# Token loads ahead of the router's weights, and the first product's copy ahead of the routing keys

### What is the reference?

```python
# x = x + tanh(g_xattn) * attention(layernorm(x), ctx, ctx)
weights = softmax(einsum('bkgsd,bktd->bkgst', qh, kh) / scale)   # 32 query heads, 8 key heads, head size 16
out = einsum('bkgst,bktd->bkgsd', weights, vh)
# x = x + tanh(g_ffn) * ffn(layernorm(x))
probs = softmax(x @ Wr)                       # 32 experts
topw, topi = top_k(probs, 4)
shared = silu(x @ Wsg) * (x @ Wsu) @ Wsd      # shared expert
shared = shared * sigmoid(x @ Wse)
# each expert takes its first 64 tokens, in token order
ye = einsum('ecf,efh->ech', silu(xe @ Wg) * (xe @ Wu), Wd)
out = shared.at[tok].add(ye[sel, posc] * w)
```

### What was edited?

On the issuing queue, the loads of the router's weights and of the two gates are issued after the loads of the first two sequences. VectorE's wait for the tanh of the gates and TensorE's wait for the router's weights move to their first use. In the first tile, ScalarE copies the first product first, then keys banks 0 and 1; the two exponentials come after the second copy of chunk 0, and keys banks 2 and 3 after its first SiLU.

```diff
@@ -253,11 +253,12 @@
 
             @block.sync
             def _(sp):
-                sp.dma_start(wr[:, :, 0:NE], Wr.rearrange("(k p) e -> p k e", p=128)).then_inc(wr_in, 16)
-                sp.dma_start(wr[:, :, NE:NE + 1], Wse.rearrange("(k p) e -> p k e", p=128),
-                             allow_slow_non_contiguous=True).then_inc(wr_in, 16)
-                sp.dma_start(gx[:, :], g_xattn.rearrange("(a n) -> a n", a=1).to_broadcast([128, 1])).then_inc(g_in, 16)
-                sp.dma_start(gf[:, :], g_ffn.rearrange("(a n) -> a n", a=1).to_broadcast([128, 1])).then_inc(g_in, 16)
+                def load_weights():
+                    sp.dma_start(wr[:, :, 0:NE], Wr.rearrange("(k p) e -> p k e", p=128)).then_inc(wr_in, 16)
+                    sp.dma_start(wr[:, :, NE:NE + 1], Wse.rearrange("(k p) e -> p k e", p=128),
+                                 allow_slow_non_contiguous=True).then_inc(wr_in, 16)
+                    sp.dma_start(gx[:, :], g_xattn.rearrange("(a n) -> a n", a=1).to_broadcast([128, 1])).then_inc(g_in, 16)
+                    sp.dma_start(gf[:, :], g_ffn.rearrange("(a n) -> a n", a=1).to_broadcast([128, 1])).then_inc(g_in, 16)
 
                 def load_in(b):
                     wait(sp, qraw_done, b.n - 1)
@@ -269,6 +270,7 @@
                     if isinstance(B.n, int) and B.n == 0:
                         load_in(B)
                         load_in(B + 1)
+                        load_weights()
                         load_in(B + 2)
                     for c in range(NC):
                         b, h = (B - 1, 1) if c == 0 else (B, 0)
@@ -516,7 +518,6 @@
                 chain.wait(dve)
                 nc.vector.memset(ks[:, :, 0:1], 1.0).then_inc(pads, 1)
                 dve.wait_ge(id0, 3)
-                dve.wait_ge(tanh_done, 2)
 
                 def stats(source, st):
 
@@ -568,6 +569,8 @@
                     for c in range(NC):
                         if c == 2 and (B - 2).ok:
                             b = B - 2
+                            if isinstance(b.n, int) and b.n == 0:
+                                dve.wait_ge(tanh_done, 2)
                             dve.wait_ge(ot_done, 2 * b.n + 2)
                             dve.wait_ge(xres_in[b.par], 16 * (b.half + 1))
                             wait(dve, x2_out[b.par], 16 * b.half)
@@ -636,7 +639,6 @@
             @block.tensor
             def _(pe):
                 pe.wait_ge(consts, 1)
-                pe.wait_ge(wr_in, 32)
                 pe.wait_ge(pads, 8)
                 mm, tr = nc.tensor.matmul, nc.tensor.transpose
 
@@ -713,6 +715,8 @@
                         if c == 2 and (B - 4).ok:
 
                             b = B - 4
+                            if isinstance(b.n, int) and b.n == 0:
+                                pe.wait_ge(wr_in, 32)
                             pe.wait_ge(xnT_done, b.n + 1)
                             pe.wait_ge(ot_done, 2 * b.n + 6 if (b + 2).ok else 2 * NB)
                             wait(pe, lg_done, b.n)
@@ -1121,31 +1125,43 @@
                         wait(act, acc_mm, TB * T.n)
                     nc.scalar.activation(hh[:, f, :], act_g, ACT.Copy).then_inc(hh_done, 1)
 
+                def copy_keys(T, f, qs):
+
+                    if T.at(0, 0) and f == 0:
+                        act.wait_ge(key_mm, 1)
+                        for q in qs:
+                            bank = (acc[:, 0, :], acc[:, 1, :], p_x[:, :], p_y[:, :])[q]
+                            nc.scalar.activation(keys[:, 512 * q:512 * q + 512], bank, ACT.Copy).then_inc(key_done, 1)
+
+                def exponents(T, f):
+
+                    if T.at(0, 0) and f == 0:
+                        act.wait_ge(dv_done, 1)
+                        nc.scalar.activation(route[:, :, TOPK:2 * TOPK], dv[:, :, :], ACT.Exp).then_inc(ew_done, 1)
+                        nc.scalar.activation(ez, zc, ACT.Exp, scale=-1.0).then_inc(ew_done, 1)
+
                 def body(T, pair, adds):
                     if T.at(0, 0):
                         split_x(0, first_block)
-                        act.wait_ge(key_mm, 1)
-                        for q, bank in enumerate((acc[:, 0, :], acc[:, 1, :], p_x[:, :], p_y[:, :])):
-                            nc.scalar.activation(keys[:, 512 * q:512 * q + 512], bank, ACT.Copy).then_inc(key_done, 1)
-                        act.wait_ge(dv_done, 1)
-                        nc.scalar.activation(route[:, :, TOPK:2 * TOPK], dv[:, :, :], ACT.Exp).then_inc(ew_done, 1)
-                        nc.scalar.activation(ez, zc, ACT.Exp, scale=-1.0).then_inc(ew_done, 1)
                     for f in range(T.nf):
                         s = T.step + f
                         act.wait_ge(p1_mm, s + 1)
                         wait(act, c22_done, s)
                         nc.scalar.activation(term[:, :], p_a[:, (T.flip + f) % 2, 0:HT], ACT.Copy).then_inc(p1_done, 1)
+                        copy_keys(T, f, (0, 1))
                         if f > 0:
                             silu(T, f - 1, 1)
                         act.wait_ge(x16_mm, s + 1)
                         wait(act, c12_done, s)
                         nc.scalar.activation(sum16, p_a[:, (T.flip + f) % 2, 0:HT], ACT.Copy).then_inc(x16_done, 1)
+                        exponents(T, f)
                         act.wait_ge(p5_mm, s + 1)
                         act.wait_ge(c11_done, s + 1)
                         nc.scalar.activation(term[:, :], p_c[:, 0:HT], ACT.Copy).then_inc(p5_done, 1)
                         if f > 0:
                             high(T, f - 1)
                         silu(T, f, 0)
+                        copy_keys(T, f, (2, 3))
                         if T.at(0, 0) and f < 3:
                             for j in range(2 * f, min(2 * f + 2, NF[0])):
                                 down_high(j)
```

### Where does the old version spend its time?

One profiled execution on the slowest core, in us unless ns is written; L12 is line 12 of the kernel. 1 busy time (PEld: TensorE's weight loads), 2 busy tenths in 40 slices (PEclk: granted clock), 3 DMA queues, 4 the chain that ended last, 5 costly groups with the idle time before them and its releaser, 6 DMA issues. The chain is left out here.

```text
span 2274.2 us, 53961 instructions
## 1 busy us (share of the span) xinstructions
PE 2192.4 (96%) x17121; PEld 1842.6 (81%) x17121; DVE 1539.9 (68%) x3135; ACT 1178.4 (52%) x2363; POOL 651.8 (29%) x1553
## 2 busy tenths in 40 slices
PE   6999999999997999999999999899999999999999
PEld 4777777777775888988889888798988989888888
DVE  6999999999996886556556556665555545455554
ACT  5888888888885433333333343433333333333332
POOL 5777777777773100000000003200000100001000
PEclk9999999999998999999999999999999999999999
DMA  3555555555554213443434435324243334344431
GB/s 82 144 141 139 147 142 134 147 143 136 143 151 125 68 65 129 147 147 110 143 120 138 141 116 174 130 96 137 84 138 92 115 101 137 98 153 157 155 104 65
DMA packets 318827, 286.25 MB, mean 126 GB/s; under 512 B 123265, under 2 KB 236929, under 8 KB 318722
## 3 DMA queue, kind: packets, MB, share of 16 engines
q1 hardware_dynamic: 314370, 272.23, 39.5%
q0 software_dynamic: 4352, 12.65, 2.1%
HBM read 195.43 MB, written 88.34 MB: 125 GB/s over the span
## 5 line engine op out<-in xcount | busy, mean ns | idle before, releaser
L1401 PE MATMUL p_a<-x_h,ws_h 128*128 128x256 f32 x1280 | 377.2, 295 | 17.3 <-ACT term L1137 10.1
L1402 PE MATMUL p_a<-x_l,ws_h 128*128 128x256 f32 x1280 | 363.0, 284 | 0.0
L1403 PE MATMUL p_a<-x_h,ws_l 128*128 128x256 f32 x1280 | 362.7, 283 | 0.0
L1115 ACT ACTIVATE chosen<-chosen 128x256 f32<-128x256 f32 x352 | 146.3, 417 | 394.2 <-DVE chosen L1319 213.0
L595 DVE TENSOR_REDUCE negmax<-p_max 128x8 f32<-128x1024 f32 x256 | 312.7, 1221 | 46.6 <-PE p_max L747 42.6
L1424 PE MATMUL acc<-wd_h,hh 128*128 128x512 f32 x704 | 277.0, 393 | 4.1 <-DVE rows L1339 3.3
L1401 PEld LDWEIGHTS p_a<-x_h,ws_h 128*128 128x128 f32 x1280 | 245.0, 191 | 38.5 <-ACT term L1137 14.2
L473 ACT ACTIVATE probs<-p_exp 128x1024 f32<-128x1024 f32 x256 | 261.3, 1021 | 27.2 <-PE p_exp L697 20.9
L1425 PE MATMUL acc<-wd_l,hh 128*128 128x512 f32 x704 | 274.9, 390 | 0.0
L1426 PE MATMUL acc<-wd_h,hl 128*128 128x512 f32 x704 | 274.5, 390 | 0.0
L1357 DVE TENSOR_TENSOR chosen<-p_b,term 128x256 f32<-128x256 f32 x176 | 74.7, 424 | 254.3 <-PE p_b L1403 153.1
(11 more groups left out here) (199 smaller groups left out, 5378.4 us busy)
## 6 DMA issues: line engine op xcount, KB each, us to landing
rows<-out_dram SPq DMA_DIRECT2D x32, 1024.0 KB, 6.4
x_raw<-xn_cols SPq DMA_DIRECT2D x124, 256.0 KB, 2.9
out_dram<-rows SPq DMA_DIRECT2D x31, 1024.0 KB, 4.3
ew<-in_L_ffn_Wg_dram SPq DMA_DIRECT2D x32, 704.0 KB, 6.2
ew<-in_L_ffn_Wu_dram SPq DMA_DIRECT2D x32, 704.0 KB, 7.5
xs<-in_x_dram SPq DMA_DIRECT2D x64, 256.0 KB, 2.7
xres<-in_x_dram SPq DMA_DIRECT2D x64, 256.0 KB, 2.9
out_dram<-x SPq DMA_DIRECT2D x64, 256.0 KB, 2.6
```

The source lines that it names most:

```text
L1115: nc.scalar.activation(act_g[:, cols], gate[:, cols], ACT.Silu).then_inc(silu2_done if half else silu1_done, 1)
L1401: mm(bank, w_h[:, a, k, :], x_h[:, b, k, :], start=start and k == 0, stop=False, skip_group_check=not start)
L1402: mm(bank, w_h[:, a, k, :], x_l[:, b, k, :], start=False, stop=False, skip_group_check=not start)
L1403: last = mm(bank, w_l[:, a, k, :], x_h[:, b, k, :], start=False, stop=(k == 1), skip_group_check=not start)
```

### How long did it take before?

| | before |
|---|---|
| median of 3 runs | 2276.56 us |
| lowest and highest | 2273.84 and 2278.61 us |
| profiled execution, time | 2276.01 us |
| profiled execution, span | 2274.2 us |
| mean granted TensorE clock | 0.994 |
| TensorE, VectorE busy | 96%, 68% |
| ScalarE, GpSimd busy | 52%, 29% |

### What did the forecast say?

TensorE was taken as busy for 96% of the span, so gaps where the kernel fills could each be gained once: 2.1 + 1.9 = 4.0 us, 2276.6 - 4.0 = 2272.6 us, range 2269.6 to 2275.6 us.

### Faster or slower?

The kernel needs nearly the same time, 0.21% less.

The changed kernel takes 2271.88 us (median of 16 runs, 2270.42 to 2273.00) against 2276.43 us for the kernel before beside it (16 runs, 2273.84 to 2279.23): 4.55 us less. The ratio is 0.9979, 95% interval 0.9972 to 0.9986, which is 3.2 to 6.4 us of 2276.4 us.

The account below looks back on a forecast made before the run.

Parts of the forecast that it names:

- The start: Kernel start: first token loads issued about 2.1 us earlier land near 4.9 us; statistics, keys and first matmuls follow, 2.1 us off.
- The gates' loads: Kernel start: the gates' loads come about 1.9 us later, but ScalarE's first copy stands well behind them.
- The other outcome that the prediction named: Kernel start: gates' and router's loads queue behind tokens, ScalarE starts near 20 us, kernel about 2282 us; chance of slower 0.06.
- The tile: First feed-forward tile: the first product's copy moved ahead, about 1.3 us kept plus possibly about 1 us from the clock; taken as 1.9 us.
- 1.3 us for the order: First feed-forward tile: first product's copy can follow the last split 2.3 us earlier, less 1.06 us, leaving about 1.3 us.
- 1 us for the clock: Behind TensorE's wait in the first feed-forward tile: granted clock, 0.53 in 721 to 726 us, may stay high, about 1 us more.
- The wait of TensorE: First feed-forward tile: TensorE's wait for the copy of the first product is cut from 4.12 us to about 1.8 us.
- The two copies of keys in the way: First feed-forward tile: two copies of keys between first SiLU and second chunk's copy, ahead of a VectorE chain, cost 1.06 us.

### Why was the prediction right?

The kernel was forecast at 2272.6 us, 4.0 us under the one before, and took 2271.88 us, 4.55 us under its neighbour. The cause of the gain is two waits, one in each of two places where the kernel fills. VectorE's wait for the first tokens is gone: its statistics begin at 4.79 us instead of 7.09 us. TensorE's wait in the first feed-forward tile, for ScalarE's copy of the first product, fell from 4.12 to 1.51 us; that brought VectorE's sum in the second chunk from 9.80 to 7.30 us behind ScalarE's last split. (A split takes the high part of a float32 operand; the last one of the tile stands just ahead of the moved copy.) That 4.0 us came so near to 4.55 us is in part chance: measured once more, the same kernel took 3.4 us less (1.4 to 5.5).

**The start, forecast 2.1 us.** The statistics came 2.30 us earlier. The forecast let the load arrive as slowly as before, near 4.9 us; it was there by the time VectorE was free, so VectorE set the pace. With the loads alone moved, the kernel took 2.0 us less (interval 0.0 to 4.1), and in the mean of eight traces, five with the loads ahead and three without, the last split of the first tile comes 1.9 us earlier where they are ahead. The interval of the time reaches zero, so it is the traces that show that the gain is carried through the first part. From TensorE's first matmuls to a VectorE line near 30 us it is 20.40 to 20.42 us in four executions in which the clock rose latest (24.9 to 27.9 us), two with the loads ahead and two without, so there the whole 2.3 us are kept (31.34 against 29.04 us). The first pair of traces, one of each kernel, suggested otherwise, with 0.06 us left of 2.30 us at the last split. Two things misled it. In the trace of before TensorE's clock had risen at 19.4 us, early; with the same code there, it rose at 26.6 and 27.9 us in two others, and from the first matmuls to that VectorE line it took 1.5 us more. And from that line to the last split the trace of the changed kernel took 1.1 us more (688.77 against 687.67 us); its second execution took 687.86 us with the same code.

**The gates' loads.** The forecast that they stay clear of ScalarE's first copy held: the tanh of the gates ended at 8.11 us, and the first copy began at 9.82 us, released by TensorE. The other outcome that the prediction named, a first copy near 20 us and a kernel of about 2282 us, did not come.

**The tile, forecast 1.9 us, measured 2.5 us in the traces.** In this stretch the term was too small. It was made of 1.3 us for the order (2.3 us earlier, less 1.06 us for the two copies of keys that now stand in front of the second chunk's copy) and 1 us for the clock, which might or might not stay high. With TensorE kept busy by extra matmuls through its old wait, the same stretch shortened by 1.23 us with the order untouched. That is the clock, and the other 1.27 us is the order. Both parts were right in size; only weighing down the clock's part to 0.6 us missed. The wait of TensorE was forecast at about 1.8 us; in the three executions with exactly this order of ScalarE it was 1.10, 1.51 and 2.06 us, and the clock stayed high. The 2.5 us are still there at the end of the first tile, 38.31 against 35.76 us from the last split. How much of them reaches the end of the kernel its time can't say: with ScalarE's order alone changed it took 1.1 us less (3.2 less to 0.9 more).

**The two copies of keys in the way, forecast 1.06 us.** They are there: the second chunk begins with a new TensorE wait of 1.02 us for ScalarE. With keys banks 2 and 3 copied one chunk later, the wait disappeared, and from ScalarE's table load to the second chunk's copy it was 2.66 us instead of 3.62 us: the copies cost 0.96 us. In that execution the clock fell after a wait of 1.85 us and took 0.98 us, so the whole stretch was no shorter. The median was 1.4 us below that of the changed kernel beside it, with overlapping runs.

On the clock the Trainium skill agrees in kind: TensorE: Matmul & The Clock Gate, What's actually happening, says that the low rate is the default, that activity releases it, and that the monitor doesn't restart with the kernel, so the moment of the rise varies. The traces agree: the rise came at 19.4 to 27.9 us in the seven executions in which nothing was added at the start, and the clock was high or low after similar waits in the tile.

**What is not the change.** The spans of the first pair of traces differ by 5.2 us, of which 2.6 us arise after the second chunk's sum, where the code is the same. There the time from the second chunk's sum to the end runs from 1542.5 to 1546.9 us over eight executions, and the trace of before has the longest. An example is TensorE's wait for gathered rows behind 760 us (waited for: us in total, times, longest), before

```profile
PE p_x L1451 <- DMA xe<-xn_rows,cur_idx: 1.4, 1, 1.4
```

the changed kernel

```profile
PE p_x L1467 <- DMA xe<-xn_rows,cur_idx: 0.6, 1, 0.6
```

and the changed kernel in a second execution

```profile
PE p_x L1467 <- DMA xe<-xn_rows,cur_idx: 1.6, 1, 1.6
```

It was 0.6 us in one and 1.6 us in the other with the same code. These 2.6 us are not put down to the change: 1.9 to 2.3 us at the start and 2.5 us in the tile already make up 4.4 to 4.8 us, and the times give 4.55 us and, measured again, 3.4 us.

**What stays open.** The times of the parts alone (2.0 us for the loads, 1.1 us for the order, 3.4 us for both measured again) have intervals of about 2 us to each side, and the order alone is not told from zero by its time; the split between the parts rests on the intervals in the traces. Open too is whether and why the loads with 24 transposes ahead of TensorE's first work take less time than the loads alone (1.9 us by medians, with overlapping intervals), since in the profiled execution the warm clock was lost again before it mattered.

### What carries over to other kernels?

Look for waits where a pipeline fills, and follow the queue of the engine whose order is changed for one more round: here the reordering took 2.61 us off one wait of TensorE and put a new one of 1.02 us in front of the next chunk. Where TensorE is the one that waits, look at the granted clock behind the wait as well, as here it was worth as much as the order (1.23 and 1.27 us). And before a small difference between two traces is explained, compare an interval within the stretch, which repeated here to 0.02 us, rather than absolute times, which carry several us of chance.

### What did the runs show of the hardware?

The moment at which the granted clock rises varied by 8.5 us (19.4 to 27.9 us) over executions whose TensorE work began at 10.9 to 11.1 us, and by 2.7 us (22.2 to 24.9 us) where it began at 8.6 us. Ahead of the first entry of this record the table by windows prints a granted clock of 1.00, although groups of four transposes take 0.99 to 1.12 us there and 0.60 to 0.63 us behind the rise; at a kernel's start the durations tell the level. A clock raised early by 24 transposes was high at 7.9 us, low again from 11.3 us, and rose for good only at 24.9 us. In the tile it was high after waits of 1.10, 1.51 and 2.06 us and fell after one of 1.85 us; with the old order it fell during the waits of 3.89, 4.12 and 4.34 us.

One VectorE line took longer in some executions over the same work. The groups of lines from 100 to 660 us (count, busy us, mean ns) show it, for the changed kernel

```profile
L539 DVE TENSOR_SCALAR qraw<-xs,mv,rs 128x512 f32<-128x512 f32 x53 | 33.5, 633 | 0.0
```

and for the same kernel in its second execution

```profile
L539 DVE TENSOR_SCALAR qraw<-xs,mv,rs 128x512 f32<-128x512 f32 x53 | 32.6, 615 | 0.0
```

The first part took about 0.9 us more from 29 us to the last split in the first of these (688.77 us against 687.86 us). All eight executions fall into the same two groups: a mean of 631 to 633 ns in the three with 688.51 to 688.77 us, and of 615 to 618 ns in the five with 687.65 to 687.86 us. The cause is open.

ScalarE's change of tables cost 1.28 us in the tile, with at most 0.02 us on either side. The Trainium skill, ScalarE: Activation LUTs, What ACT_TABLE_LOAD costs, gives 1283 ns for the load, and the trace agrees. The drain that the page adds to it, for about 2.66 us in all, does not show in this trace.
